# Query projection taken out of the head loop, and loads moved between queues, in a fused attention and FFN layer

**Profiler page.** How to read it: one execution, slowest core, us unless ns; L and a number is a source line. 1 busy time by engine, 2 the same in 40 slices (tenths; PEclk the granted TensorE clock), 3 DMA queues, 4 the chain that set the end, 5 groups by cost and what they waited for, 6 DMA issues and landing times.

```text
span 7861.8 us, 98284 instructions; the slowest of 8 cores (7826.2 to 7861.8 us)
## 1 busy us (share of the span) xinstructions
PE 6345.6 (81%) x29648; PEld 3393.0 (43%) x46736; DVE 1943.3 (25%) x2428; ACT 1222.4 (16%) x1931; POOL 364.9 (5%) x567
## 2 busy tenths in 40 slices
PE   1366666777777777779999999999978988699888
PEld 0233333333333333345555555555534544344444
DVE  1444553555555555520000000000000000000000
ACT  1333332333333333310000000000000000000000
POOL 0000000000000000000000000000001111111111
PEclk9966667888888888889999999999989999899999
DMA  9633338977655111034444444444444444544444
GB/s 149 169 130 129 143 136 131 118 103 104 89 82 78 21 21 21 15 59 88 89 90 85 82 86 86 86 83 88 90 144 139 150 146 147 194 141 148 145 137 137
DMA packets 241373, 841.22 MB, mean 107 GB/s; under 512 B 105442, under 2 KB 113652, under 8 KB 190496
## 3 DMA queue, kind: packets, MB, share of 16 engines
q0 software_dynamic: 101104, 587.44, 36.6%
q1 hardware_dynamic: 121392, 213.93, 8.5%
q10 hardware_dynamic: 18432, 33.56, 1.3%
HBM read 1126.93 MB, written 171.44 MB: 165 GB/s over the span
## 4 chain that ended last, share of the span: by engine, by line
PE 72%; DVE 11%; DMA 6%; issue 3%; another core or an unknown queue 3%; ACT 3%; ACTq 0%; DVEq 0%; SPq 0%; POOLq 0%; POOL 0%
PE P L598 13%; PE P L556 8%; PE P L559 8%; PE P L567 8%; PE P L564 8%; PE P L523 4%; PE P L467 4%; PE P L612 4%; PE P L461 4%; PE P L424 3%; DMA wob<-wo_bf 3%; PE P L499 3%; DVE rzrow L668 3%; PE P L502 3%
## 5 line engine op out<-in xcount | busy, mean ns | idle before, releaser
L598 PE MATMUL P<-wdb,hblk 128*128 128x512 bf16 x5504 | 1211.9, 383 | 96.1 <-DVE sgb L787 53.2
L556 PE MATMUL P<-xn,wgb 128*128 128x512 bf16 x2752 | 1044.0, 379 | 12.6 <-DMA wub<-wu 12.6
L559 PE MATMUL P<-xn,wgb 128*128 128x512 bf16 x2752 | 1043.9, 379 | 0.0
L564 PE MATMUL P<-xn,wub 128*128 128x512 bf16 x2752 | 1043.0, 379 | 0.0
L567 PE MATMUL P<-xn,wub 128*128 128x512 bf16 x2752 | 1043.0, 379 | 0.0
L859 ACT ACTIVATE ptb<-usb 128x768 bf16<-128x768 f32 (+3 forms) x960 | 686.5, 715 | 1495.1 <-DVE usb L712 1405.6
L712 DVE SCALAR_TENSOR_TENSOR usb<-rpsb,P 128x768 f32<-128x768 f32 (+3 forms) x960 | 762.7, 794 | 502.2 <-PE P L523 350.8
L461 PE MATMUL P<-ptb,vkm 128*128 128x128 bf16 (+3 forms) x1920 | 469.6, 329 | 422.3 <-DVE rzrow L668 400.5
L409 PE MATMUL P<-I_bf,xntok 128*128 128x128 bf16 x2176 | 348.7, 265 | 564.4 <-DVE xntok L646 500.0
L612 PE MATMUL P<-wob,atblk 128*128 128x512 bf16 x2048 | 493.9, 402 | 222.3 <-DVE gbuf L776 124.3
L751 DVE SCALAR_TENSOR_TENSOR hstg<-P,au_t,sgs 128x512 bf16<-128x512 f32 x86 | 64.5, 751 | 2271.6 <-ACT sgs L874 2271.6
(11 more groups left out here) (75 smaller groups left out, 5065.1 us busy)
## 6 DMA issues: line engine op xcount, KB each, us to landing
wdb<-wdt_bf POOLq DMA_DIRECT2D x168, 1024.0 KB, 5.7
xtile<-x_cov SPq DMA_DIRECT2D x120, 1024.0 KB, 7.2
wdt_bf<-wdt POOLq DMA_DIRECT2D x32, 2752.0 KB, 56.4
wgb<-wg POOLq DMA_DIRECT2D x86, 1024.0 KB, 8.9
wub<-wu POOLq DMA_DIRECT2D x86, 1024.0 KB, 13.3
wob<-wo_bf POOLq DMA_DIRECT2D x128, 512.0 KB, 4.2
wqb<-wq POOLq DMA_DIRECT2D x32, 1024.0 KB, 11.6
wo_bf<-wo POOLq DMA_DIRECT2D x16, 2048.0 KB, 36.5
```

What stands on the lines that cost most here:

```text
L556: t.matmul(P[:, pg0, :], wgb[:, i % 2, cc, :], xn[:, cc * 1024:cc * 1024 + 512], start=(cc == 0), stop=(cc == HC - 1))
L559: t.matmul(P[:, pg1, :], wgb[:, i % 2, cc, :], xn[:, cc * 1024 + 512:(cc + 1) * 1024], start=(cc == 0), stop=(cc == HC - 1))
L564: t.matmul(P[:, pu0, :], wub[:, i % 2, cc, :], xn[:, cc * 1024:cc * 1024 + 512], start=(cc == 0), stop=(cc == HC - 1))
L598: ins = t.matmul(P[:, sl + 4 * j, :], hblk[sl][:, icx, :], wdb[:, slot + j, :], start=(icx == 0), stop=(icx == IC - 1))
```

**Old kernel.**

| what | us |
|---|---|
| time, median of 3 runs | 8179.99 (8092.41 to 8645.4) |
| the profiled execution's own time | 7863.32 |
| its span (slowest core) | 7861.8 |
| TensorE busy | 6345.6 (81%) |
| VectorE busy | 1943.3 (25%) |
| ScalarE busy | 1222.4 (16%) |
| chain that ended last: TensorE, VectorE, DMA | 72%, 11%, 6% |
| one copy of wdt to bf16, issue to landing (median of 32) | 56.4 |
| one load of a half tile of x, issue to landing (median) | 7.2 |
| one load of wqb, issue to landing (median) | 11.6 |

**Reference program.**

```python
xn = _layernorm(x)                        # x: (2, 4096, 4096) f32
# attention: 32 query heads of 128, one key and one value head, causal, ALiBi
qkv = xn @ Wqkv
scores = jnp.einsum('bqhd,bkd->bhqk', q, k) * scale
scores = jnp.where(causal, scores + slopes * (pos_k - pos_q), NEG_INF)
probs = jax.nn.softmax(scores, axis=-1)
s = jnp.einsum('bhqk,bkd->bqhd', probs, v).reshape(B, S, H) @ Wo
# FFN: 4096 -> 11008 -> 4096
h = silu(xn @ Wg.T * ag) * (xn @ Wu.T * au)
g = silu((h @ Wd.T) * ad)
out = x + s * g
```

**Patch.**

- The step "qp" is gone. The projections of heads 0 and 1 are made before the first head; that of head h+2 is made in two halves of 32 matmuls, behind the steps 8 and 22 of head h, in PSUM bank 7. Each matmul has a weight load of its own (before, two shared one). VectorE moves each half to qtb, which now holds two heads.
- wqb is still one tile; it is loaded again once both halves of a head are made.
- The broadcast of the reciprocal goes to the group's own output bank in place of bank 7.
- usb has three buffers in place of two. To make room, atn2 shares memory with atstg, and rzbsb and rzrow are moved.
- The second half of each tile of x is loaded by GpSimd's queue in place of SyncE's. The loads of wkvb come behind the fourth tile. The 8 copies at the start are gone: all 48 now follow the loads of wqb, two by two.

```diff
 M["qtb"] = 172160
-M["usb"] = 174208
-M["ptb"] = 182400
-M["atstg"] = 188544
-M["rzbsb"] = 190592
-M["atn2"] = 192640
-M["rzrow"] = 194688
-assert M["rzrow"] + 2048 <= 198624
+M["usb"] = 176256
+M["ptb"] = 188544
+M["atstg"] = 194688
+M["rzbsb"] = M["ag_t"]
+assert M["atstg"] + 2048 <= 198624
...
-    qtb = sb("qtb", [128, 1024], BF16)
-    usb = sb("usb", [128, 2, 2, 512], F32)
+    qtb = sb("qtb", [128, 2, 1024], BF16)
+    usb = sb("usb", [128, 3, 2, 512], F32)
     ptb = sb("ptb", [128, 3, 2, 512], BF16)
     atstg = sb("atstg", [128, 2, 512], BF16)
     rzbsb = sb("rzbsb", [128, 2, 512], BF16)
+    atn2 = atstg
...
-        steps.append(("qp", h))
         for X in (0, 1):
             for kt in range(NKT[X]):
                 for pr in (0, 1):
                     steps.append(("pr", h, X, kt, pr))
     NSTEP = len(steps)
+    NSH = 30
...
-                q.dma_start(xtile[:, i % 2, 2048:4096], src[:, 2048:4096]
-                            ).then_inc(SM[f"s_x{i % 2}b"], 16)
             q.wait_ge(SM["b_p1"], 4)
             q.dma_start(rpsb[:], rp[:, :]).then_inc(SM["s_rp"], 16)
...
-            for f in range(2):
-                g.dma_start(wkvb[:, f, :, :], wkv4[f, :, :, :]).then_inc(SM["s_wkv"], 16)
             conv = ([("d", i) for i in range(32)] + [("o", i) for i in range(16)])
...
-            for _ in range(8):
-                emit_conv(conv.pop(0))
+            for i in range(NT):
+                if i >= 2:
+                    g.wait_ge(SM["s_xn"], i - 1)
+                src = (x_own[i * 128:(i + 1) * 128, :] if i < 8
+                       else x_cov[(i - 8) * 128:(i - 7) * 128, :])
+                g.dma_start(xtile[:, i % 2, 2048:4096], src[:, 2048:4096]
+                            ).then_inc(SM[f"s_x{i % 2}b"], 16)
+                if i == 3:
+                    for f in range(2):
+                        g.dma_start(wkvb[:, f, :, :], wkv4[f, :, :, :]
+                                    ).then_inc(SM["s_wkv"], 16)
             g.wait_ge(SM["s_xn"], NT)
             g.nop().then_inc(SM["b_p1"], 1)
             g.wait_ge(SM["b_p1"], 4)
-            nsteph = 1 + 2 * (NKT[0] + NKT[1])
             for h in range(NH):
                 if h >= 1:
-                    g.wait_ge(SM["s_stepdone"], nsteph * (h - 1) + 1)
+                    g.wait_ge(SM["s_qpmm"], 2 * h)
                 g.dma_start(wqb[:, :, :], wq4[h, :, :, :]).then_inc(SM["s_wq"], 16)
                 for _ in range(2):
                     if conv:
...
                     if g >= 2:
                         t.wait_ge(SM["s_atev"], g - 1)
+                        t.wait_ge(SM["s_rzb"], g - 1)
                     if g >= 1:
                         t.wait_ge(SM["s_zev"], g)
+                    if g < 2:
+                        t.wait_ge(SM["s_qtr"], 4)
...
-                ins = t.matmul(P[:, 7, :], ones_bf[0:1, :], rzbf[0:1, tX, :],
-                               start=True, stop=True)
+                ins = t.matmul(P[:, 4 + 2 * (tg % 2), :], ones_bf[0:1, :],
+                               rzbf[0:1, tX, :], start=True, stop=True)
                 ins.then_inc(SM["s_rzmm"], 1)
                 tail = None
                 return ins
+
+            def emit_qp_half(j, half):
+                t.wait_ge(SM["s_wq"], 16 * (j + 1))
+                if j >= 2:
+                    t.wait_ge(SM["s_qtr"], 2 * j + half)
+                bk = 7 if j >= 2 else (0, 1, 4, 5)[2 * j + half]
+                for cc in range(HC):
+                    t.ldweights(wqb[:, cc, :])
+                    ins = t.matmul(P[:, bk, :], wqb[:, cc, :],
+                                   xn[:, cc * 1024 + 512 * half:
+                                      cc * 1024 + 512 * half + 512],
+                                   start=(cc == 0), stop=(cc == HC - 1))
+                ins.then_inc(SM["s_qpmm"], 1)
+
+            for j in range(2):
+                for half in range(2):
+                    emit_qp_half(j, half)
 
             for si, stp in enumerate(steps):
                 cur_si[0] = si
                 if si >= 2:
                     t.wait_ge(SM["s_stepfree"], si - 1)
                 pb = si % 2
-                if stp[0] == "qp":
-                    h = stp[1]
-                    t.wait_ge(SM["s_wq"], 16 * (h + 1))
-                    for cc in range(HC):
-                        t.ldweights(wqb[:, cc, :])
-                        t.matmul(P[:, 2 * pb, :], wqb[:, cc, :],
-                                 xn[:, cc * 1024:cc * 1024 + 512],
-                                 start=(cc == 0), stop=(cc == HC - 1))
-                        ins = t.matmul(P[:, 2 * pb + 1, :], wqb[:, cc, :],
-                                       xn[:, cc * 1024 + 512:(cc + 1) * 1024],
-                                       start=(cc == 0), stop=(cc == HC - 1))
-                    ins.then_inc(SM["s_stepdone"], 1)
-                    if tail is not None and si > tail_armed + 8:
-                        emit_tail_mm()
-                else:
...
-                    if first and X == 0:
-                        t.wait_ge(SM["s_stepfree"], si)
...
+                _, h, X, kt, pr = stp
+                li = si % NSH
...
+                if li == 0:
+                    t.wait_ge(SM["s_qtr"], 2 * h + 2)
+                for j in (0, 1):
+                    ci = 2 * pr + j
+                    t.ldweights(ktsb[:, kcol + ci * 128: kcol + (ci + 1) * 128])
+                    ins = t.matmul(P[:, 2 * pb + j, 0:N],
+                                   ktsb[:, kcol + ci * 128: kcol + (ci + 1) * 128],
+                                   qtb[:, h % 2, qoff:qoff + N],
+                                   start=True, stop=True)
...
+                if li == 8 and h + 2 < NH:
+                    emit_qp_half(h + 2, 0)
+                if li == 22 and h + 2 < NH:
+                    emit_qp_half(h + 2, 1)
...
             def emit_tail_v(entry):
                 th, tX, lpi = entry
                 tg = gidx[(th, tX)]
+                if tg >= 2:
+                    v.wait_ge(SM[f"s_atsp{tX}"], 16 * (tg // 2))
                 v.wait_ge(SM["s_ptfree"], lpi + 1)
                 tv.wait_self(v)
                 ins = v.tensor_copy(atstg[:, tX, :], P[:, 4 + 2 * (tg % 2), :])
...
                 th, tX, tg = entry
                 v.wait_ge(SM["s_rzmm"], tg + 1)
                 tv.wait_self(v)
-                ins = v.tensor_copy(rzbsb[:, tX, :], P[:, 7, :])
+                ins = v.tensor_copy(rzbsb[:, tX, :], P[:, 4 + 2 * (tg % 2), :])
                 tv.inc(ins, SM, "s_rzb", 1)
                 th2 = tg // 2
                 if th2 >= 1:
...
                                       rzbsb[:, tX, :], ALU.mult)
                 tv.inc(ins, SM, "s_atn2", 1)
 
+            def emit_qtr(j, half):
+                bk = 7 if j >= 2 else (0, 1, 4, 5)[2 * j + half]
+                v.wait_ge(SM["s_qpmm"], 2 * j + half + 1)
+                tv.wait_self(v)
+                ins = v.tensor_scalar(qtb[:, j % 2, 512 * half:512 * half + 512],
+                                      P[:, bk, :], SCALE, None, ALU.mult)
+                tv.inc(ins, SM, "s_qtr", 1)
+
+            for j in range(2):
+                for half in range(2):
+                    emit_qtr(j, half)
+
             for si, stp in enumerate(steps):
-                if stp[0] == "qp":
-                    h = stp[1]
-                    v.wait_ge(SM["s_stepdone"], si + 1)
-                    tv.wait_self(v)
-                    ins = v.tensor_scalar(
-                        qtb[:, :].rearrange("p (a b) -> p a b", a=2),
-                        P[:, 2 * (si % 2):2 * (si % 2) + 2, :],
-                        SCALE, None, ALU.mult)
-                    tv.inc(ins, SM, "s_stepfree", 1)
-                else:
...
-                    if pr_cnt2 >= 2:
-                        v.wait_ge(SM["s_pt"], pr_cnt2 - 1)
...
+                _, h, X, kt, pr = stp
+                li = si % NSH
+                if li == 2 and 2 <= h + 1 < NH:
+                    emit_qtr(h + 1, 1)
+                if li == 16 and h + 2 < NH:
+                    emit_qtr(h + 2, 0)
+                lo, ns = CFG[X][kt]
+                N = ns * 128
+                first = (kt == 0 and pr == 0)
+                last = (kt == NKT[X] - 1 and pr == 1)
+                pb = si % 2
+                ub = pr_cnt2 % 3
+                o = RP_OFF[(X, kt)] + 2 * pr * N
+                v.wait_ge(SM["s_stepdone"], si + 1)
+                if pr_cnt2 >= 3:
+                    v.wait_ge(SM["s_pt"], pr_cnt2 - 2)
...
             while pend_t:
                 while pend_t2:
                     emit_tail_v2(pend_t2.pop(0))
...
                 _, h, X, kt, pr = stp
                 N = CFG[X][kt][1] * 128
                 ubp = pr_cnt3 % 3
-                ubu = pr_cnt3 % 2
+                ubu = pr_cnt3 % 3
                 s.wait_ge(SM["s_stepfree"], si + 1)
                 if pr_cnt3 >= 3:
                     s.wait_ge(SM["s_ptfree"], pr_cnt3 - 2)
```

(64 more changed lines are left out.)

**After the run.** The kernel now needs 2.1% less time.

The changed kernel takes 0.9788 of the time before (95% interval 0.9724 to 0.9853), so it is 2.1% faster, with an interval that reaches over both sides of the 2% line. Carried to the 8179.99 us of the table that is 8007 us. Its own median of ten runs was 7764.48 us, beside 8136.2 us for ten runs of the kernel before. In some executions the cores of one die are granted a lower clock and take longer; they stand in the medians, not in the ratios, and where a profile caught such a die, the cores of the other, undisturbed die are read.

A forecast was written before the change was run, and what follows sets the result against it. It took stage 1 as held by its own chain once the copies' waits go, and TensorE as stage 2's busiest engine; -180 - 100 + 60 = -220 us takes 8180 to 7960 us, range 7820 to 8110.

The forecast's parts named there:

- Stage 1, forecast -180 us: Layer norm: without the eight copies, nearly all 209 us of VectorE's first-tile waits go, some 25 us stay; 180 us off.
- Stage 2, forecast -100 + 60 = -40 us: Attention: 100 us won from TensorE's waits for qtb and from refills and usb's third buffer, 60 us lost at the start.
- The loss at the start: Start of stage 2: the second wqb load comes behind two copies, the third behind two more; 60 us lost.
- The gain: Stage 2's heads: the 64.5 us wait for qtb goes, and about half as much again; 100 us won.
- where the pipeline refills: At each head of stage 2: refills and usb's third buffer win about half as much again as the 64.5 us.
- The 400 us behind the reciprocal: Stage 2's group boundaries: the 400.5 us of waits stay, since no half of a projection stands there.
- The rival named in the forecast: Stage 2: wqb some 15 us late in each of 16 heads, 240 us back, about 8200 us; no separate chance given.

The follow-up runs named there:

- stage 1's part alone: The kernel before with only the change's stage 1 loads and copies, its old attention loop kept: ratio 0.9784 (0.9615 to 0.9954), 7668.0 us on the undisturbed die.

**Why the prediction was right, and where its sizes were off.**

**The outcome and its main cause.** The kernel became 2.1% faster because eight DRAM-to-DRAM copies of weights no longer fill the DMA engines while stage 1, the layer norm, loads its first tiles of x. With those two lines removed from the old kernel and nothing else, stage 1 ended at 1020.3 us in place of 1208.4 us, and the kernel took 0.9737 of the time (0.9629 to 0.9846), as much as the full change within the intervals. The copies stood in GpSimd's queue and the loads of x in SyncE's, so it was not their place in a queue that held the loads but the engines that both use: a load of half a tile took 61.8 us with the copies (median of the first 16) and 7.4 us without. The reordered loop of stage 2, the attention, without the stage 1 part took 1.0011 (0.9982 to 1.0039).

**Stage 1, forecast -180 us, measured -183 us.** The argument held at each step. VectorE's 209 us of waits for the first tiles fell to 24 us. Behind them the stage kept its pace (966 matmuls in 300 us against 970) with a DMA share of 0.38, and VectorE's waits for ScalarE inside the layer norm stayed as they were (419.5 and 421.4 us). Loading the second half of x from GpSimd's queue did not add to it. The Trainium skill, page "DMA: Bandwidth & Descriptors", section "Issuing engines are not separate DMA queues", says that transfers issued from different engines run on the same 16 DMA engines. The loads of x that slow down under copies of another queue agree, and so do the two ends of stage 1, 1020.3 us with one queue for x and 1025.2 us with two.

**Stage 2, forecast -100 + 60 = -40 us, measured +7 us.** Here even the sign of the sum was wrong. The mechanisms were the ones named, and both terms were mis-sized.

- The loss at the start came to 82.5 us, not 60. It is TensorE's waits of 54.8 and 27.7 us for the second and third load of wqb, the tile of the projection's weights; the first load's wait is as before (29.4 and 30.3 us). These two small loads stood behind two copies each. With the copies begun two heads later the waits became 8.7 us and nothing, and the undisturbed die's time fell from 7668.0 to 7596.2 us. So this was the queue in front of the load, and hardly the single buffer.
- The gain came to some 75 us, not 100, since with the loss of 82.5 us the stage is only 7 us longer. TensorE's wait for qtb, the projected queries, 64.5 us, did go. The further 35 us "where the pipeline refills" and from a third buffer for usb, the scores on their way to ScalarE, came to about 11: VectorE's wait for ScalarE fell only from 100.1 to 81.6 us, and TensorE's for usb rose from 22.4 to 36.1 us. The median period of a head went from 66.8 to 64.8 us.

The Trainium skill, page "DMA: Bandwidth & Descriptors", section "Queues, rings and completion order", says for the hardware queues that each DMA engine takes the descriptors of a ring in their order. These loads went through GpSimd's queue, and the trace shows the same there: the load of wqb lands in 7.7 us at the least and in 54.1 us with two copies ahead, 8 us after the second of them has landed.

**"The 400 us behind the reciprocal stay"** was right. Each head's two groups of queries end with a reciprocal of the row sums, for which TensorE waits 6.3 us (400.5 us in all before, 400.1 after). It is why a change that takes 14 us of projection out of each head's start wins only 2 us. The projection still costs TensorE its 14 us a head, now at places where it had other work to do: the changed kernel's last head, with no projection in it, takes 51.0 us and not 64.8. With the same two halves put where TensorE waits for the reciprocal, the wait fell to 29 us, the undisturbed die to 7383 us from 7667 us, and a head with its projection to 50.9 us where the DMA engines left room.

**The rival named in the forecast**, that shorter heads fill the DMA engines and wqb arrives late in each of 16 heads, did not come about: the three waits for wqb are the load of the first head and the two at the start, and the later heads have none. It is real all the same, and the limit lies between the two loops. A head with its two copies needs some 59 us of DMA, and the change brings the head only to 64.8 us. When the halves were moved, the head could have taken 51 us and took 59 us, with a DMA share of 1.00 and 193.6 us of waits for wqb in 16 waits before 2000 us (85.6 us of them are the waits for the first and second load).

**The sum.** Forecast -220 us, measured -172 us in the profile: 3 us more in stage 1, 47 us less in stage 2, 4 us less elsewhere. The forecast ratio was 0.973. The time came out near the forecast because stage 1 was most of it and was right. The chance of 0.67 for more than 2% was too high for a gain that, with stage 1's part alone counted, comes to 2.3%: it hung on the 40 us of stage 2, which did not come.

**What to carry to other kernels.**

Before a loop is reordered, look at what bulk traffic runs beside its small loads or stands ahead of them in their queue. Copies in another queue slowed the first loads through the shared DMA engines: keeping eight of them away gave 183 us. Copies ahead in the same queue held the small loads of stage 2: two heads without copies gave 64 to 72 us more. A piece of independent work is worth its full length only where the engine waits; put it into the longest wait that the list names, ahead of the instruction that waits, not at even distances. When a loop gets shorter, work out anew what its period asks of the DMA engines, since the wait that comes next may already stand within a few us.

**What the runs showed of the hardware.**

- The DMA share is no measure of the room that is left. The same 109 GB/s appeared with a share of 0.84 before and 0.71 after (1500 to 1700 us), and in one execution of the changed kernel 108 GB/s appeared with 0.84 on core 0 and 0.67 on core 2. The ceiling for this mix of casting copies, with all cores at it, shows where the share stays at 1.00: 117 to 118 GB/s, while stage 1's loads without the copies reach 218 GB/s in their first 100 us at a share of 0.69.
- Each wait is paid for a second time in the granted clock. TensorE idles 6.4 us behind the reciprocal (changed kernel, up to 2829.9 us), and the two 512-column products behind it take 1.03 us at a granted clock of 0.50, the lower of its two levels (1.2 GHz). From 2835 us on it is 1.00, the upper level (2.4 GHz), at which two such products take 0.59 us (1148.7 us, granted clock 1.00). The mean granted clock of stage 2 was 0.87 before and 0.89 to 0.90 after, and 0.99 to 1.00 between 2100 and 2700 us with the halves moved into the waits. Of the 14 us by which the head became shorter there (64.9 to 50.9 us), the two waits explain 12.7 us; that the rest is the clock is likely and not shown apart. The Trainium skill, page "TensorE: Matmul & The Clock Gate", section "HAM oscillation — how this bites in real kernels", describes such a loop, there with waits for DMA, whose waits send each new piece back to the low clock; the traces agree for waits on VectorE.
- A reciprocal over 512 values on one partition takes VectorE 3.35 us, against 0.69 us for its copy of 128 x 512 out of PSUM. With the copies around it on the same engine it holds TensorE for 6.3 us, twice a head.
